# Graph attention on one core: the sent half attended in one go, the statistics behind the mask half, and GpSimd's subtraction in halves

## Chip, core and metric

The kernel runs on one core of a Trainium2 chip. The metric is device time in microseconds of one launch, the median of several runs. A profiled execution adds a trace of every instruction of the engines: TensorE (PE; its weight loads are PEld), VectorE (DVE), ScalarE (ACT), GpSimd (POOL), SyncE (SP), and of the DMA queues.

## What is computed

Dense masked attention with 4096 nodes, 128 features and two heads of 64, then a projection, a leaky ReLU, a residual and a layer norm:

```
q = (x @ Wq).reshape(N, HEADS, DH)      # N = 4096, HEADS = 2, DH = 64; k and v alike
scores = jnp.einsum('nhd,mhd->hnm', q * SCALE, k)
scores = jnp.where(adj[None, :, :] > 0, scores, NEG_INF)
attn = jax.nn.softmax(scores, axis=-1)
sat = jnp.einsum('hnm,mhd->nhd', attn, v).reshape(N, V_DIM)
out = concatenate([sat[:2048] @ weightr, sat[2048:] @ weightd]) + bias
return _layernorm(x + leaky_relu(out, 0.01))
```

The adjacency matrix is 4096 x 4096 int32, dense in memory.

## The kernel before

**Tiles and slots.** The 4096 query rows are 32 tiles of 128. One tile and one head are a unit; the units run in the order tile 0 head 0, tile 0 head 1, tile 1 head 0, and so on, 64 units. Each engine has its own program, written out by hand as a list of calls in slots: a slot is the work that an engine does while one unit is current. Four slots (two tiles, both heads) make a `pair`, 16 pairs in all. The first and last pairs are written out; the middle ones are passes of a loop on each engine (VectorE and ScalarE: pairs 2 to 14, 13 passes, 26 tiles; GpSimd: 2 to 13; TensorE and SyncE: 1 to 14). Every engine runs its list in order, and semaphores tie them together. All values go in two parts, a float16 value and a float16 remainder ("hi" and "lo"), so that matmuls keep nearly float32 precision.

**A unit's way.** A unit has 4096 key columns, taken as four score blocks of 1024.
- `score` (TensorE, L665) makes one block, four matmuls, in a double buffer in PSUM. `mask_max` (VectorE, L499; `take(0)` to `take(3)` in a slot) adds the mask, writes the block to `rows` in SBUF and keeps the row maximum. A score may start when the take two before it is over.
- `top_of` (L506), then ScalarE's `shift_of` (L384) and `exps` (L391) make exponentials in `rows`, first of the columns 2048 to 4095 (the sent half), then of 0 to 2047 (the turned half).
- The turned half goes through TensorE: `turn` (L675) transposes 1024 columns into PSUM, ScalarE copies them to `p_hi` (L397), VectorE subtracts to get `p_lo` (L510), and `attend_turned` (L681, L682) multiplies with v. `turn` waits for the exponentials and for the `p_lo` before it.
- The sent half goes through the DMA engines: GpSimd's `upper_send` casts it to `d_parts` (L302), `lower_send` subtracts (L307), SyncE's `send` issues a transposing DMA (L227) from `d_parts` to `dt_parts`, and TensorE's `attend_sent` (L681, L682, 16 blocks of 128 keys) multiplies it with v. In slot u, GpSimd works on unit u + 1 and `attend_sent` on unit u - 1. take(1) of unit u may write over the sent columns only when the subtraction of the same head is over.
- The adjacency matrix is loaded by GpSimd (`load_adj`, L296, half a tile in each slot) and made into a mask by VectorE's `mask_half` (L486), one half in each slot. In h = 0 slots the mask half is the one that take(1) of the same slot needs (`masked`), since the blocks are taken in the order 0, 2, 3, 1.
- The end of a tile: `slope` and `leaky` (L519, L525), GpSimd's `add_x` (L320) makes the residual, `statistics`, `mean_variance`, `add_eps` (L530, L534, L538) in the h = 0 slot two tiles later, GpSimd's power (L326), `offset_of` (L544) and ScalarE's `normalise` (L415).

In a loop, VectorE and GpSimd wait for some semaphores through register values (`wait_apart`), and a few register instructions stand between a wait and the instruction behind it.

## Time and profile before

| | |
|---|---|
| median of 3 runs | 626.91 us (624.42 to 627.44) |
| the profiled execution | 624.86 us, of which the trace's span is 623.0 us |
| busy: PE, DVE, ACT, POOL | 582.8, 554.7, 463.9, 453.5 us |
| granted TensorE clock, mean | 0.994 of full speed |

Busy times of TensorE are those of pipelined matmuls, whose records overlap; a busy TensorE is not one at its peak. A matmul group's start-to-start distance tells what it really occupies. The DMA share is the mean share of the core's 16 DMA engines that had a packet under way; packets overlap, so it can be over 1.

### The profile page before, as it was taken

The page shows a single profiled execution, that of the slowest core. Times are in us where ns is not written, and L with a number is a line of the kernel's source. Part 1 is how long each engine was busy: PE and PEld are TensorE (multiplying, and loading weights), DVE is VectorE, ACT ScalarE, POOL GpSimd, SP SyncE. Part 2 cuts the span into 40 slices and gives each one's busy share as a digit, 9 for nine tenths or more (in the row PEclk, how much of TensorE's full clock was granted, in tenths as well). Part 3 has the DMA queues.
Part 4 walks back from the last instruction along what each step waited for, and adds up shares of the span by engine and source line. Part 5 has one row for each costly group of instructions (what it writes and reads, how often), then busy time and mean ns, then how long its engine had stood idle before and what let it go on. Part 6 is the DMA issues. An engine that isn't in the chain of part 4 may idle for free.

```text
span 623.0 us, 18266 instructions
## 1 busy us (share of the span) xinstructions
PE 582.8 (94%) x6530; PEld 434.2 (70%) x6530; DVE 554.7 (89%) x1022; ACT 463.9 (74%) x599; POOL 453.5 (73%) x294
## 2 busy tenths in 40 slices
PE   6987999999999999999999999999999999999973
PEld 4454777777776777777777777777777777777763
DVE  4798999999999999999999999999999999999942
ACT  4556778787777787777777787878787877878771
POOL 1026877788778877787778777887788777877771
PEclk9998999999999999999999999999999999999998
DMA  7999999999999999999999999999999999999762
GB/s 183 210 216 210 178 185 172 191 190 186 193 171 181 178 193 177 180 188 182 187 173 182 178 192 175 180 186 190 181 172 181 189 182 175 189 184 186 124 126 58
DMA packets 285249, 111.39 MB, mean 179 GB/s; under 512 B 266800, under 2 KB 275760, under 8 KB 284720
## 3 DMA queue, kind: packets, MB, share of 16 engines
q1 hardware_dynamic: 276448, 77.61, 65.5%
q0 software_dynamic: 8784, 33.56, 34.1%
q8 instruction: 10, 0.16, 0.1%
q14 instruction: 7, 0.06, 0.0%
HBM read 69.73 MB, written 2.10 MB: 115 GB/s over the span
## 4 chain that ended last, share of the span: by engine, by line
PE 47%; DVE 18%; issue 16%; DMA 9%; ACT 4%; POOL 3%; DVEq 2%; SPq 1%; POOLq 0%; ACTq 0%
PE ps L665 19%; PE ps L675 9%; DVE rows L499 9%; PE ps L681 8%; DMA dt_parts<-d_parts 4%; PE ps L682 4%; DVE p_lo L510 3%; DVE mask L486 3%; POOL d_parts L307 3%; DMA q_lo<-dt_parts 2%; PE ps L710 2%; ACT rows L391 2%; DMA mask<-in_adj_dram 1%; DMA x_rows<-in_x_dram 1%; DVE active L525 1%
## 5 line engine op out<-in xcount | busy, mean ns | idle before, releaser
L499 DVE CUSTOM_DVE_ANT_0 rows<-ps,mask 128x1024 f32<-128x1024 f32 x256 | 307.1, 1218 | 32.7 <-PE ps L675 17.6
L391 ACT ACTIVATE rows<-rows,shift,exp_scale 128x2048 f32<-128x2048 f32 x128 | 268.5, 2098 | 0.0
L307 POOL TENSOR_TENSOR d_parts<-rows,d_parts 128x2048 f16<-128x2048 f32 x64 | 262.2, 4097 | 1.8
L302 POOL CAST d_parts<-rows 128x2048 f16<-128x2048 f32 x64 | 121.2, 1894 | 121.9 <-ACT rows L391 107.7
L397 ACT CAST p_hi<-ps 128x1024 f16<-128x1024 f32 x128 | 128.4, 1003 | 55.5 <-PE ps L675 55.4
L665 PE MATMUL ps<-k_split,q_hi 128*128 128x512 f16 x512 | 153.3, 381 | 15.1 <-DVE maxes L499 14.9
L510 DVE TENSOR_TENSOR p_lo<-ps,p_hi 128x1024 f16<-128x1024 f32 x128 | 155.7, 1217 | 8.0 <-ACT p_hi L397 7.9
L665 PE MATMUL ps<-k_split,q_lo 128*128 128x512 f16 x512 | 152.7, 380 | 0.0
L675 PEld LDWEIGHTS ps<-ident,rows 128*128 128x128 f32 x1024 | 113.7, 141 | 45.2 <-DVE p_lo L510 21.4
L675 PE MATMUL ps<-ident,rows 128*128 128x128 f32 x1024 | 136.6, 277 | 6.7 <-ACT rows L391 3.7
L681 PE MATMUL ps<-v_split,dt_parts 128*128 128x128 f16 x1024 | 103.8, 220 | 1.4 <-DMA dt_parts<-d_parts 1.4
L681 PE MATMUL ps<-v_split,p_hi 128*128 128x128 f16 x1024 | 103.9, 220 | 0.8 <-DVE active L525 0.8
L682 PE MATMUL ps<-v_split,p_lo 128*128 128x64 f16 x1024 | 100.6, 193 | 0.0
L682 PE MATMUL ps<-v_split,dt_parts 128*128 128x64 f16 x1024 | 100.5, 193 | 0.0
L681 PEld LDWEIGHTS ps<-v_split,dt_parts 128*128 128x128 f16 x1024 | 90.2, 98 | 9.2 <-DMA dt_parts<-d_parts 2.0
L681 PEld LDWEIGHTS ps<-v_split,p_hi 128*128 128x128 f16 x1024 | 90.3, 98 | 8.2 <-DVE p_lo L510 1.0
L682 PEld LDWEIGHTS ps<-v_split,p_lo 128*128 128x128 f16 x1024 | 88.6, 98 | 7.9
L682 PEld LDWEIGHTS ps<-v_split,dt_parts 128*128 128x128 f16 x1024 | 88.6, 98 | 7.9
L665 PEld LDWEIGHTS ps<-k_split,q_lo 128*128 (+1 forms) x512 | 50.2, 98 | 60.9 <-issue 0.5
L384 ACT ACTIVATE shift<-top,neg_scale 128x1 f32<-128x1 f32 x64 | 18.4, 288 | 46.2 <-DVE top L506 46.2
L665 PEld LDWEIGHTS ps<-k_split,q_hi 128*128 (+1 forms) x512 | 34.7, 98 | 22.8 <-DVE maxes L499 21.0
L486 DVE TENSOR_SCALAR mask<-x_cols 128x2048 bf16<-128x2048 bf16 x58 | 39.9, 688 | 0.0
(65 smaller groups left out, 411.6 us busy)
## 6 DMA issues: line engine op xcount, KB each, us to landing
x_cols<-in_adj_dram POOLq DMA_DIRECT2D x58, 512.0 KB, 6.8
mask<-in_adj_dram POOLq DMA_DIRECT2D x3, 1024.0 KB, 8.8
x_rows<-in_x_dram SPq DMA_DIRECT2D x4, 512.0 KB, 5.8
out_dram<-normed SPq DMA_DIRECT2D x32, 64.0 KB, 5.9
q_hi<-dt_parts SPq DMA_DIRECT2D x4, 256.0 KB, 11.7
q_lo<-dt_parts SPq DMA_DIRECT2D x4, 256.0 KB, 13.8
dt_parts<-d_parts SPq DMA_TRANSPOSE x64, 8.6
q_hi<-dt_parts SPq DMA_DIRECT2D x4, 192.0 KB, 5.2
```

What stands on the lines that cost most here:

```text
L302: nc.gpsimd.tensor_copy(d_parts[:, h, 0, :], rows[:, h, SEND_COLS]).then_inc(send_hi_ready, 1)
L307: nc.gpsimd.tensor_tensor(d_parts[:, h, 1, :], rows[:, h, SEND_COLS], d_parts[:, h, 0, :], ALU.subtract)\
L384: nc.scalar.activation(shift[:, h:h + 1], top[:, h:h + 1], ACT.Copy, bias=LIFT, scale=neg_scale[:, :])\
L391: nc.scalar.activation(rows[:, h, c], rows[:, h, c], ACT.Exp, bias=shift[:, h:h + 1], scale=exp_scale[:, :], accum_out=sums[:, par, h, par ...
L397: nc.scalar.copy(p_hi[:, s % 4, :], turned_probs).then_inc(hi_ready, 1)
L486: nc.vector.tensor_scalar(mask[:, par, c], src, 0.0, MASKED, ALU.is_le, ALU.mult).then_inc(masked, 1)
L499: nc.vector.tensor_tensor_reduce(out=rows[:, h, c], in0=wide_scores(par), in1=mask[:, tile_par, c], scale=1.0, scalar=2 * MASKED, op0=ALU. ...
L510: nc.vector.tensor_tensor(p_lo[:, s % 4, :], turned_probs, p_hi[:, s % 4, :], ALU.subtract)\
L665: last = nc.tensor.matmul(wide_scores(par)[:, i * CHUNK:(i + 1) * CHUNK], q[:, h, tile_cols], k_split[:, h, c], start=q is q_hi, stop=q is ...
L675: last = nc.tensor.transpose(turned_probs[:, b * P:(b + 1) * P], rows[:, h, c], ident[:, :])
L681: nc.tensor.matmul(ps[:, SAT + h, 0:2 * DH], hi, v, start=start, stop=False, skip_group_check=True)
L682: return nc.tensor.matmul(ps[:, SAT + h, 0:DH], lo, v[:, 0:DH], start=False, stop=stop, skip_group_check=True)
```

## The change

There are three edits.

1. VectorE: in an h = 0 slot `statistics` moves from behind take(2) to behind the mask half, ahead of take(1).
2. TensorE: `attend_sent` does its 16 blocks in one go, ahead of the score `ahead(3)`; before, eight stood ahead of it and eight behind it.
3. GpSimd: `lower_send` does the subtraction in two instructions of 1024 columns; the load of the adjacency half is issued between them, where before it was issued between the cast and the subtraction.

```diff
-            def lower_send(unit, h, tile):
-
-                wait_apart(pool, send_hi_ready, unit + 1)
-                nc.gpsimd.tensor_tensor(d_parts[:, h, 1, :], rows[:, h, SEND_COLS], d_parts[:, h, 0, :], ALU.subtract)\
-                  .then_inc(send_lo_ready, 1)
+            def lower_send(unit, h, part):
+
+                if part == 0:
+                    wait_apart(pool, send_hi_ready, unit + 1)
+                c = slice(part * HALF // 2, (part + 1) * HALF // 2)
+                sub = nc.gpsimd.tensor_tensor(d_parts[:, h, 1, c], rows[:, h, SEND_COLS][:, c], d_parts[:, h, 0, c],
+                                              ALU.subtract)
+                if part == 1:
+                    sub.then_inc(send_lo_ready, 1)
...
                         upper_send(unit + 1, 1 - h, tile + h)
+                        lower_send(unit + 1, 1 - h, 0)
                     if h == 0 and not (first and r == 0) and not last:
                         load_adj(tile + 2, 1)
                     elif h == 1 and not (last or (isinstance(p, int) and p == PAIRS - 2 and r == 1)):
                         load_adj(tile + 3, 0)
                     if not (last and k == 3):
-                        lower_send(unit + 1, 1 - h, tile + h)
+                        lower_send(unit + 1, 1 - h, 1)
...
                     if h == 1:
                         invert_sums(tile, r)
+                    elif not first:
+                        statistics(tile - 2, r)
                     take(1)
                     take(2)
-                    if h == 0 and not first:
-                        statistics(tile - 2, r)
-                    elif h == 1 and not (first and r == 0):
+                    if h == 1 and not (first and r == 0):
                         slope(tile - 1)
...
-            def attend_sent(unit, h, tile, half):
-                if half == 0:
-                    pe.wait_ge(sent[h], 16 * (tile + 1))
-                for b in range(half * HBLOCKS // 2, (half + 1) * HBLOCKS // 2):
+            def attend_sent(unit, h, tile):
+                pe.wait_ge(sent[h], 16 * (tile + 1))
+                for b in range(HBLOCKS):
                     last = weigh(h, HBLOCKS + b, dt_parts[:, h, 0, b, :], dt_parts[:, h, 1, b, :], False,
                                  b == HBLOCKS - 1)
-                if half == 1:
-                    last.then_inc(attended_send, 1)
+                last.then_inc(attended_send, 1)
...
                     if begun:
-                        attend_sent(unit - 1, 1 - h, tile - 1 + h, 0)
+                        attend_sent(unit - 1, 1 - h, tile - 1 + h)
                     ahead(3)
-                    if begun:
-                        attend_sent(unit - 1, 1 - h, tile - 1 + h, 1)
```

Line numbers behind the first edit are larger after the change: VectorE's mask half is L492, its takes L505, the statistics L536; GpSimd's subtraction is L309.

VectorE, the first h = 0 slot of a pass of its loop, from the mask half on, before (names with a REGISTER_ALU are register instructions that carry a wait):

```order
L486 TENSOR_SCALAR mask<-x_cols 128x2048 [waits adj_loaded1]
L491 REGISTER_ALU
L496 REGISTER_ALU [waits masked]
L177 REGISTER_ALU [waits send_lo_ready]
L499 ISA rows,maxes<-ps,mask 128x1024 [waits scored]
L499 ISA maxes 128x1
L177 REGISTER_ALU
L499 ISA rows,maxes<-ps,mask 128x1024 [waits scored]
L499 ISA maxes 128x1
L530 BN_STATS stats<-resid 128x6 [waits resid_ready]
L509 REGISTER_ALU
L510 TENSOR_TENSOR p_lo<-ps,p_hi 128x1024 [waits hi_ready]
```

And after:

```order
L492 TENSOR_SCALAR mask<-x_cols 128x2048 [waits adj_loaded1]
L536 BN_STATS stats<-resid 128x6 [waits resid_ready]
L497 REGISTER_ALU
L502 REGISTER_ALU [waits masked]
L177 REGISTER_ALU [waits send_lo_ready]
L505 ISA rows,maxes<-ps,mask 128x1024 [waits scored]
L505 ISA maxes 128x1
L177 REGISTER_ALU
L505 ISA rows,maxes<-ps,mask 128x1024 [waits scored]
L505 ISA maxes 128x1
L515 REGISTER_ALU
L516 TENSOR_TENSOR p_lo<-ps,p_hi 128x1024 [waits hi_ready]
```

The statistics stand ahead of the wait for `masked`, and nothing but a register instruction is left between the second take and the subtraction.

GpSimd, a slot of its loop, before:

```order
L302 CAST d_parts<-rows 128x2048 [waits sent0]
L177 ISA
L296 ISA [waits masked]
L296 DMA x_cols<-in_adj_dram 128x2048
L307 TENSOR_TENSOR d_parts<-rows,d_parts 128x2048 [waits send_hi_ready]
L313 TENSOR_TENSOR total<-sums 128x2 [waits probs_turn]
```

And after:

```order
L302 CAST d_parts<-rows 128x2048 [waits sent0]
L309 TENSOR_TENSOR d_parts<-rows,d_parts 128x1024 [waits send_hi_ready]
L177 ISA
L296 ISA [waits masked]
L296 DMA x_cols<-in_adj_dram 128x2048
L309 TENSOR_TENSOR d_parts<-rows,d_parts 128x1024
L317 TENSOR_TENSOR total<-sums 128x2 [waits probs_turn]
```

The load and its wait for `masked` stand behind half of the subtraction, and the wait for the cast is no longer covered by the issue of the load.

## Rows read from the trace of the kernel before

**Rows 1.** Stretches: busy us (count) of each engine, TensorE clock, DMA share, GB/s.

```profile
130.00:560.00 430.00, 420.02 (x4878) 315.58 (x4877) 402.54 (x757) 337.31 (x440) 343.77 (x222) 1.00 1.04 183
```

**Rows 2.** Waits from 200 to 500 us: waiting <- releaser: total us, times, longest.

```profile
DVE rows L499 <- PE ps L675: 8.9, 17, 0.8
...
PE ps L665 <- DVE maxes L499: 6.2, 17, 0.4
DVE rows L499 <- DVE mask L486: 5.4, 17, 0.4
```

**Rows 3.** Timeline of VectorE, 311 to 324 us: start, us, instruction, [idle before].

```profile
312.35 1.22 DVE L499 CUSTOM_DVE_ANT_0 rows<-ps,mask 128x1024 f32<-128x1024 f32 x1
...
314.21 1.22 DVE L499 CUSTOM_DVE_ANT_0 rows<-ps,mask 128x1024 f32<-128x1024 f32 x1 [0.32 <-PE ps L675]
...
316.57 0.68 DVE L486 TENSOR_SCALAR mask<-x_cols 128x2048 bf16<-128x2048 bf16 x1
317.53 1.23 DVE L499 CUSTOM_DVE_ANT_0 rows<-ps,mask 128x1024 f32<-128x1024 f32 x1 [0.27 <-DVE mask L486]
...
318.68 1.22 DVE L499 CUSTOM_DVE_ANT_0 rows<-ps,mask 128x1024 f32<-128x1024 f32 x1
...
319.82 0.29 DVE L530 BATCH_NORM_STATS2 stats<-resid 128x6 f32<-128x128 f32 x1
320.03 1.21 DVE L510 TENSOR_TENSOR p_lo<-ps,p_hi 128x1024 f16<-128x1024 f32 x1
```

**Rows 4.** Timeline of TensorE, 310 to 321 us.

```profile
310.83 0.59 PE L665 MATMUL ps<-k_split,q_lo 128*128 128x512 f16 x2
...
312.81 1.05 PE L675 MATMUL ps<-ident,rows 128*128 128x128 f32 x8
...
318.31 0.19 PE L682 MATMUL ps<-v_split,dt_parts 128*128 128x64 f16 x1
318.82 0.60 PE L665 MATMUL ps<-k_split,q_hi 128*128 128x512 f16 x2 [0.31 <-DVE maxes L499]
...
320.37 0.60 PE L665 MATMUL ps<-k_split,q_hi 128*128 128x512 f16 x2
```

**Rows 5.** Timeline of GpSimd, 315 to 325 us.

```profile
315.56 0.46 POOL L320 TENSOR_TENSOR resid<-active,x_rows 128x128 f32<-128x128 f32 x1
317.75 1.89 POOL L302 CAST d_parts<-rows 128x2048 f16<-128x2048 f32 x1 [1.73 <-ACT rows L391]
319.58 0.58 POOL L296 DMA_DIRECT2D x_cols<-in_adj_dram  x1
320.18 4.09 POOL L307 TENSOR_TENSOR d_parts<-rows,d_parts 128x2048 f16<-128x2048 f32 x1
```

**Rows 6.** Timeline of ScalarE, 318 to 321 us.

```profile
318.84 2.10 ACT L391 ACTIVATE rows<-rows,shift,exp_scale 128x2048 f32<-128x2048 f32 x1
320.84 0.19 ACT L391 ACTIVATION_READ_ACCUMULATOR rows<-rows,shift,exp_scale 128x1 f32 x1
```

**Rows 7.** Timeline of GpSimd in the last pair, where no adjacency load is left.

```profile
573.17 1.89 POOL L302 CAST d_parts<-rows 128x2048 f16<-128x2048 f32 x1 [1.48 <-ACT rows L391]
575.14 4.09 POOL L307 TENSOR_TENSOR d_parts<-rows,d_parts 128x2048 f16<-128x2048 f32 x1
```

**Rows 8.** Issue to landing: transposes 200 to 500 us, adjacency loads there, transposes 60 to 120 us.

```profile
DMA to landing us min/median/max: 6.7/8.6/9.0
...
DMA to landing us min/median/max: 5.9/6.8/7.7
...
DMA to landing us min/median/max: 7.0/9.1/11.3
```

**Rows 9.** Timeline near the start, rows of three engines.

```profile
87.22 0.99 DVE L486 TENSOR_SCALAR mask<-x_cols 128x2048 bf16<-128x2048 bf16 x1
...
98.68 0.23 PE L681 MATMUL ps<-v_split,dt_parts 128*128 128x128 f16 x1 [0.64 <-DMA dt_parts<-d_parts]
...
105.24 0.68 DVE L486 TENSOR_SCALAR mask<-x_cols 128x2048 bf16<-128x2048 bf16 x1
105.26 0.97 POOL L320 TENSOR_TENSOR resid<-active,x_rows 128x128 f32<-128x128 f32 x1
```

More of the change, by code:

```diff
@@ L346, in _ @@
             lower_send(0, 0, 0)
+            lower_send(0, 0, 1)
             def pair(p, last):
@@ L808, in _ @@
             attend_turned(2 * UNITS - 1, 2 * UNITS - 1, UNITS - 1, TILES - 1, 1)
-            attend_sent(UNITS - 1, 1, TILES - 1, 0)
-            attend_sent(UNITS - 1, 1, TILES - 1, 1)
+            attend_sent(UNITS - 1, 1, TILES - 1)
             turn_sat(TILES - 1)
```

## The prediction

> **What bounds the kernel now.** I read four views. First the table of stretches: in the long middle of the run TensorE, VectorE and the DMA engines are all nearly full, with VectorE 402.5 us busy of 430 and the DMA share at 1.04 [rows 1]. Shares do not name the bound, and the waits must. In 300 us of that middle, each of the following occurs 17 times, once for each tile, so a tile takes 300 / 17 = 17.6 us: VectorE waits 0.52 us for a transposition on TensorE, TensorE waits 0.36 us for a masked maximum, and VectorE waits 0.32 us for its own mask [rows 2]. GpSimd, ScalarE and the transposing DMAs do not appear as waited for by TensorE or VectorE there.
>
> Second, the order of time on VectorE in one h = 0 slot [rows 3]. take(0) starts at 314.21, the mask half at 316.57 and ends at 317.25, take(1) starts only at 317.53, although nothing else is queued: it waits for that mask half. Then take(2) at 318.68, the statistics at 319.82, and the subtraction p_lo at 320.03. The reader should see two things: a hole of 0.28 us behind the mask, and a small instruction that costs 0.21 us (319.82 to 320.03) in front of p_lo, where VectorE is otherwise without a gap.
>
> Third, TensorE in the same slot [rows 4]. The first half of the sent attention starts its last block at 318.31, then TensorE is idle until take(1) lets the score at 318.82 go. The second half runs from about 319.69 (318.82 + 0.87 for a score's four matmuls) to the next score at 320.37, 0.68 us for eight blocks. Score and transposition follow; the transposition needs p_lo, which ends at 320.03 + 1.21 = 321.24. The scores before it end at 320.37 + 0.87 = 321.24 too. So in this slot TensorE and VectorE arrive together. From there TensorE has no hole until its transposition of the h = 1 slot, for which VectorE waits (0.32 us ahead of 314.21 [rows 3]). **The cycle of a tile** is: take(1) of h = 0, take(2), statistics, p_lo, TensorE through the h = 1 slot, take(0), p_lo, mask, hole, take(1). What is taken from this cycle is gained once for each tile.
>
> **Statistics behind the mask half.** The instruction takes 0.29 us. Behind the mask it starts 317.17 to 317.25 and ends 317.46 to 317.54; take(1) started at 317.53 anyway [rows 3]. So it costs 0 to 0.01 us there, covered by the wait for the mask, and its 0.21 us in front of p_lo go. If the cover were gone (if take(1) began to count only behind the statistics), it would cost 0.21 us, that is, nothing would be gained. It needs GpSimd's residual, which ends at 315.56 + 0.46 = 316.02 [rows 5], 1.1 us early. There are 30 statistics in the main part; 26 lie in the 13 passes of VectorE's loop. The four in passes written out have no such hole, and I give them zero.
>
> **Sent attention in one go.** No instruction is added. In an h = 0 slot the second 0.68 us goes into TensorE's idle time: the block after 318.31 ends the first half at about 318.35, the second half then ends at 319.03, the score starts at 319.03 instead of 318.82 and ends at 319.90, and the next one waits for take(2) (318.68 + 1.22 = 319.90, say 319.96) and ends at 320.82, 0.42 us earlier than now. Without this, TensorE would still end its scores at 321.24 and eat the whole 0.21 us of VectorE; with it, p_lo at 321.03 decides. One more input is there at 321.03: the exponentials that the transposition reads, 320.84 + 0.19 [rows 6]. So three arrivals meet, and 0.21 us is also the most that can be gained; a faster VectorE alone would give no more. In h = 1 slots the score ahead of take(3) moves back by 0.68 us. Now its last pair is started at 310.83 and over at 311.42; with everything 0.21 earlier that becomes 311.89, against a take(3) due at 312.35 - 0.21 = 312.14 [rows 3, 4]. It fits with 0.25 us, if the path from the score to the take costs less than that. Its bounds: 0 (hidden), and 0.1 us if it costs as much as from the last transposition to take(0), 312.81 + 1.05 to 314.21 = 0.35 us. That would be 26 x 0.1 = 2.6 us given back. I take 0, since the take's other waits are long over.
>
> **GpSimd in halves.** Now cast start to subtraction start is 2.43 us with the adjacency load between (317.75 to 320.18 [rows 5]), and 1.97 without it (573.17 to 575.14 [rows 7]). A half subtraction is not in the trace: below, half of 4.09 = 2.05 us; above, the line through the 128-column residual (0.46) and 4.09 gives 2.15. The issue takes 0.60 (319.58 to 320.18). New sum 1.97 + 2.15 + 0.60 + 2.15 = 6.87 against 2.43 + 4.09 = 6.52: 0.35 us later, or 0.15 with the lower value. I take 0.3. Nobody waits for it in the middle: take(1) needs the subtraction that ended at 315.56, 2 us before; the statistics have 1.1 us; GpSimd itself idles before each cast. After the last pair's final subtraction the run does follow it, so 0.2 us is lost at the end.
>
> **The adjacency load moves behind the first half**, some 2.3 us later. It lands 6.8 us (at most 7.7) after its issue and is used a tile later, so it has over 5 us left. The transposing DMA, issued after the subtraction, lands 8.6 us later, at most 9.0 [rows 8]; its result is used 11 us after the subtraction at the earliest (it ends at 320.18 + 4.09 = 324.27 [rows 5], and the sent attention that now starts 0.7 before 318.31 is at 335.3 a tile later). That leaves 2 us for 0.3. Near the start it is otherwise: landings of up to 11.3 us [rows 8], and TensorE waits 0.64 us for one at 98.68 [rows 9]. There the adjacency load is issued while a transposing DMA moves data. Issued later it stays out of it: I count -0.6 us, with ends +0.6 (a statistics that meets its residual late: the one at 105.26 took 0.97 us and ended 0.3 behind its mask [rows 9]) and -2.
>
> **Sum.** 26 x 0.21 = -5.5; start -0.6; end +0.2: -5.9 us. The profiled execution took 624.86 us with a span of 623.0; the median shown is 626.91, 2.05 higher, and the three runs spread over 3 us. So 619.0 for such an execution and **621.0** for the median.
>
> **Rivals.** (a) *Nothing is gained* because the DMA engines set the pace: share 1.04 [rows 1]. Then each 0.2 us saved comes back as a wait for a landing. For it: the share. Against: no wait for dt_parts in the middle [rows 2], and the share near 1 counts packets that queue. Also in this case: the hole does not cover the statistics. Time 625 to 628, say 626.5. (b) *Slower, by GpSimd meeting VectorE's mask.* The mask takes 0.68 us in the middle but took 0.99 at 87.22 [rows 3, 9], when GpSimd was at work beside it. In the middle each mask starts in a GpSimd pause: residual over at 316.02, mask at 316.57. My 0.3 leaves 0.25 us of 0.55. From 0.55 on, every second h = 0 slot, 13 in all, pays 0.31 and loses its 0.21: -5.9 + 13 x 0.52 = +0.9, 627.8. From about 0.85 on, where the other masks are reached, 52 masks pay 0.31: 26 x 0.62 = 16.1 less 5.9, 637. (c) *More is gained*: the start loses its waits for landings altogether, 2 us more, 619.
>
> By the Trainium skill (GPSIMD Engine Reference, Specifications), GpSimd shares its SBUF interfaces with VectorE and contends with instructions in a two-port mode or with two SBUF inputs. By that rule the overlap in (b) is what must not happen, and any lengthening of GpSimd's chain speaks against this change; the 0.99 against 0.68 us agrees with it.
>
> **How the numbers follow.** Forecast 0.62 (618.5 to 624); (a) 0.18; (b) 0.14, of which 0.06 stays within half a per cent; (c) 0.06. Half a per cent, 3.1 us, is about what a measurement of this kernel can tell from no change. Faster 0.68, same 0.24, slower 0.08. The range from 618.3 to 627.5 takes in the forecast and (a), 0.8 together, and leaves out the rest. The forecast alone would be 618.5 to 624, its upper end with 2.6 us given back.
>
> **What the changed profile would show.** Right: the wait for the mask before take(1) is shorter or gone, take(2) is followed by p_lo at once, the distance from tile to tile falls from 17.6 to 17.4 us, TensorE's wait for maxes moves from the first to the second score, a subtraction half takes 2.1 us, masks stay at 0.68, and no wait for a landing at 98. Wrong: the statistics stand in front of an equally long hole (a); masks of 0.9 us or a wait for the residual (b); take(3) waiting for its score in h = 1 slots; TensorE waiting for dt_parts.

## The result, and the profile after

The changed kernel takes 623.15 us (median of 16 runs, 620.88 to 625.13) against 626.19 us of the kernel before (16 runs, 624.21 to 631.25). The ratio is 0.9945 with a 95% interval of 0.9928 to 0.9963: 3.4 us faster. The forecast was 621.0, a gain of 5.9. Ratios, here and below, are of fast runs alone; one run in the slower state is left out of them in each of two experiments (630.35 us with the one go in h = 0 slots only, 629.6 us with the small statistics).

The profiled execution took 625.13 us, which is the longest of the 16. From its page (busy time, share of the span, instructions):

```profile
PE 587.6 (94%) x6530; PEld 432.6 (70%) x6530; DVE 556.2 (89%) x1022; ACT 464.1 (75%) x599; POOL 471.6 (76%) x358
```

GpSimd has 64 instructions more and is 18 us busier than in the kernel before (453.5 us). The halves are 12 us of it (the subtractions take 274.5 us for 262.2); 6 us are `inverse_deviation`, the power instruction, which takes 0.76 us in the mean for 0.56 (see rival (b) below). The waits from 200 to 500 us (waiting <- releaser: total us, times, longest), to be held against [rows 2]:

```profile
PEld ps L681 <- DVE p_lo L516: 15.9, 34, 0.6
...
PEld ps L671 <- issue: 9.3, 17, 0.6
DVE rows L505 <- PE ps L681: 8.9, 17, 0.8
```

VectorE's wait for its mask (5.4 us, 17 times) and TensorE's wait for the first masked maximum (6.2 us, 17 times) are gone from the list. TensorE now waits ahead of the second score instead; its weight load stands in the list with 9.3 us and "issue". VectorE's wait for the transposition is there as before, 8.9 us, 17 times. VectorE in an h = 0 slot (start, us, instruction, [idle before]), to be held against [rows 3]:

```profile
299.89 0.68 DVE L492 TENSOR_SCALAR mask<-x_cols 128x2048 bf16<-128x2048 bf16 x1
300.49 0.29 DVE L536 BATCH_NORM_STATS2 stats<-resid 128x6 f32<-128x128 f32 x1
300.94 1.22 DVE L505 CUSTOM_DVE_ANT_0 rows<-ps,mask 128x1024 f32<-128x1024 f32 x1 [0.16 <-issue]
...
302.09 1.22 DVE L505 CUSTOM_DVE_ANT_0 rows<-ps,mask 128x1024 f32<-128x1024 f32 x1
...
303.23 1.22 DVE L516 TENSOR_TENSOR p_lo<-ps,p_hi 128x1024 f16<-128x1024 f32 x1
```

From the mask to take(1) are 1.05 us in this slot and 0.95 in the next h = 0 slot (317.22 to 318.17). The kernel before has the same two distances in turn, 1.05 (299.05 to 300.10) and 0.96 (316.57 to 317.53). So the statistics fit behind the mask, and p_lo follows take(2) at once. GpSimd, to be held against [rows 5]:

```profile
309.71 1.89 POOL L302 CAST d_parts<-rows 128x2048 f16<-128x2048 f32 x1 [1.45 <-ACT rows L397]
311.78 2.15 POOL L309 TENSOR_TENSOR d_parts<-rows,d_parts 128x1024 f16<-128x1024 f32 x1 [0.18 <-POOL d_parts L302]
313.86 0.59 POOL L296 DMA_DIRECT2D x_cols<-in_adj_dram  x1
314.48 2.15 POOL L309 TENSOR_TENSOR d_parts<-rows,d_parts 128x1024 f16<-128x1024 f32 x1
316.58 0.46 POOL L324 TENSOR_TENSOR resid<-active,x_rows 128x128 f32<-128x128 f32 x1
```

The chain from the start of the cast to the start of the residual is 6.87 us, against 6.48 to 6.50 before, counted in the same way (317.75 to 324.23).

**Where the time went.** To compare traces I use the starts of take(0), one for each unit. Units are counted from the third one (0 to 61), as in the expectations below. Four stretches add up to the span: the start up to unit 0, the run-in to unit 12, the 22 tiles from unit 12 to 56, and the end behind unit 56. These are worked out from the timeline of VectorE, with the difference to the kernel before in brackets:

| profiled execution | to unit 0 | 0 to 12 | us per tile, 12 to 56 | behind 56 | span |
|---|---|---|---|---|---|
| before | 50.6 | 105.0 | 17.641 | 79.29 | 623.0 |
| after | 52.5 (+1.9) | 105.3 (+0.3) | 17.470 (-0.171) | 79.85 (+0.56) | 622.0 |

A tile is 0.17 us shorter, not 0.21, and the end is 0.56 us longer, although three of the shorter slots lie in it: at the last take(0), unit 61, the changed kernel was 0.45 us ahead of where unit 56 had put it, and behind it loses 1.01. The 1.9 us at the very start need an explanation of their own (last experiment).

### The profile page after: what moved, and what is told of

Its sections match the earlier page's. It is cut to its first block, busy times and chain, and to the rows that moved or that the text cites. A ratio compares the mean times of both kernels' runs of the same rounds, so it can differ in the third digit from the quotient of the medians.

```text
span 622.0 us, 18330 instructions
## 1 busy us (share of the span) xinstructions
PE 587.6 (94%) x6530; PEld 432.6 (70%) x6530; DVE 556.2 (89%) x1022; ACT 464.1 (75%) x599; POOL 471.6 (76%) x358
## 4 chain that ended last, share of the span: by engine, by line
PE 38%; issue 21%; DVE 18%; DMA 10%; POOL 7%; ACT 2%; SPq 2%; DVEq 1%; POOLq 0%
PE ps L671 13%; PE ps L681 9%; DVE rows L505 8%; PE ps L687 8%; POOL d_parts L309 5%; DMA dt_parts<-d_parts 5%; DVE p_lo L516 5%; PE ps L688 4%; DMA q_lo<-dt_parts 2%; PE ps L714 2%; ACT rows L397 2%; DMA mask<-in_adj_dram 1%; SPq L262 1%; POOL x_cols L296 1%; DMA x_rows<-in_x_dram 1%
## 5 line engine op out<-in xcount | busy, mean ns | idle before, releaser
L505 DVE CUSTOM_DVE_ANT_0 rows<-ps,mask 128x1024 f32<-128x1024 f32 x256 | 307.4, 1219 | 27.7 <-PE ps L681 15.4
L309 POOL TENSOR_TENSOR d_parts<-rows,d_parts 128x1024 f16<-128x1024 f32 x128 | 274.5, 2146 | 11.2 <-POOL d_parts L302 8.6
L687 PE MATMUL ps<-v_split,dt_parts 128*128 128x128 f16 x1024 | 95.7, 220 | 2.3 <-DMA dt_parts<-d_parts 2.3
L688 PE MATMUL ps<-v_split,dt_parts 128*128 128x64 f16 x1024 | 93.9, 193 | 0.0
L687 PEld LDWEIGHTS ps<-v_split,dt_parts 128*128 128x128 f16 x1024 | 88.7, 98 | 2.9 <-DMA dt_parts<-d_parts 2.9
L688 PEld LDWEIGHTS ps<-v_split,dt_parts 128*128 128x128 f16 x1024 | 87.8, 98 | 0.7
L671 PEld LDWEIGHTS ps<-k_split,q_hi 128*128 (+1 forms) x512 | 37.3, 98 | 31.1 <-issue 14.4
L492 DVE TENSOR_SCALAR mask<-x_cols 128x2048 bf16<-128x2048 bf16 x58 | 39.8, 686 | 0.0
```

Source lines behind the costliest of these rows:

```text
L309: sub = nc.gpsimd.tensor_tensor(d_parts[:, h, 1, c], rows[:, h, SEND_COLS][:, c], d_parts[:, h, 0, c], ALU.subtract)
L492: nc.vector.tensor_scalar(mask[:, par, c], src, 0.0, MASKED, ALU.is_le, ALU.mult).then_inc(masked, 1)
L505: nc.vector.tensor_tensor_reduce(out=rows[:, h, c], in0=wide_scores(par), in1=mask[:, tile_par, c], scale=1.0, scalar=2 * MASKED, op0=ALU. ...
L671: last = nc.tensor.matmul(wide_scores(par)[:, i * CHUNK:(i + 1) * CHUNK], q[:, h, tile_cols], k_split[:, h, c], start=q is q_hi, stop=q is ...
L687: nc.tensor.matmul(ps[:, SAT + h, 0:2 * DH], hi, v, start=start, stop=False, skip_group_check=True)
L688: return nc.tensor.matmul(ps[:, SAT + h, 0:DH], lo, v[:, 0:DH], start=False, stop=stop, skip_group_check=True)
```

## Experiments

### Each edit alone

My first theory was the prediction's: statistics alone gain nothing, since TensorE would take the 0.21 us of VectorE, and only together with the sent attention in one go is anything gained. The rival: the statistics gain it alone. The first kernel is the statistics' edit alone:

```diff
+                    elif not first:
+                        statistics(tile - 2, r)
                     take(1)
                     take(2)
-                    if h == 0 and not first:
-                        statistics(tile - 2, r)
```

> The statistics moved behind the mask half, nothing else. Theory A (three arrivals meet ahead of TensorE's transposition in the h = 0 slot: its own scores, p_lo and the exponentials): without the sent attention in one go TensorE's scores still end where they did, so nearly nothing is gained, 0 to -1.0 us against before; tile distance 17.64 us or little under it. Theory B (VectorE alone sets the pace): the whole 0.17 to 0.21 us of each of 26 tiles is gained here already, -4.5 us.

620.59 us (12 runs) against 625.94, ratio 0.9936 (0.9914 to 0.9959). A tile takes 17.447 us, 0.194 less than before and 0.023 less than in the changed kernel. The prediction's condition, that TensorE must be shortened too, falls.

The second is the sent attention in one go, alone:

```diff
                         attend_sent(unit - 1, 1 - h, tile - 1 + h, 0)
-                    ahead(3)
-                    if begun:
                         attend_sent(unit - 1, 1 - h, tile - 1 + h, 1)
+                    ahead(3)
```

> The sent attention in one go, nothing else. Theory A: TensorE waits shorter for the first maximum and longer for p_lo, no gain, 0 us; in one h = 1 slot of four the take(3) can wait 0.04 us for its score, so up to +0.5 us. Theory C (TensorE's idle time ahead of the score is what bounds the tile): the gain is here, -4 us or more.

Ratio 1.0018 (0.9995 to 1.0042), 17.639 us per tile, end behind unit 56 +0.40 us. It gains nothing anywhere, and costs in the end. The third is GpSimd's two changes without the others (its part of the diff ahead of the prediction):

> GpSimd's subtraction in halves with the adjacency load between them, nothing else. Theory A: nobody waits for GpSimd in the middle, tile distance unchanged at 17.64 us, and start and end lose 0.3 to 1.2 us. Theory D (the load out of the transposing DMA's way is worth something): landings of 6.9 instead of 8.6 us and a shorter start, -1 to -2 us.

Ratio 1.0006 (0.9989 to 1.0023), 17.639 us per tile, end +0.46 us. The fourth is the first two diffs together:

> Both edits of VectorE and TensorE, without GpSimd's. Theory A: the whole gain of the middle, tile distance 17.47 us, without the loss at start and end: -4.5 to -5.5 us against before, so 1 to 2 us under the changed kernel (621 to 622 us). Theory D: GpSimd's edit is needed for part of the gain, so this one is slower than the changed kernel (over 623.2 us).

620.80 us (6 runs), ratio 0.9936 (0.9911 to 0.9960), 17.466 us per tile, end +0.07. It has the changed kernel's tile to 0.004 us.

**Why TensorE gave way.** TensorE in the kernel before, in the slot of [rows 3, 4], matmuls and then the weight load of the transposition:

```profile
320.80 0.59 PE L665 MATMUL ps<-k_split,q_lo 128*128 128x512 f16 x2
321.29 1.09 PE L675 MATMUL ps<-ident,rows 128*128 128x128 f32 x8
322.22 0.22 PE L681 MATMUL ps<-v_split,p_hi 128*128 128x128 f16 x1
...
321.29 0.86 PEld L675 LDWEIGHTS ps<-ident,rows 128*128 128x128 f32 x8 [0.38 <-DVE p_lo L510]
```

And with the statistics' edit alone:

```profile
301.83 0.59 PE L665 MATMUL ps<-k_split,q_lo 128*128 128x512 f16 x2
302.26 1.04 PE L675 MATMUL ps<-ident,rows 128*128 128x128 f32 x8
303.13 0.22 PE L681 MATMUL ps<-v_split,p_hi 128*128 128x128 f16 x1
...
302.12 0.94 PEld L675 LDWEIGHTS ps<-ident,rows 128*128 128x128 f32 x8 [0.19 <-DVE p_lo L510]
```

From the score's last matmuls to what follows the transposition are 1.42 us before (320.80 to 322.22) and 1.30 now. Two things are in it. Before, the transposition started 0.06 us behind the end of the score (320.80 + 0.43 = 321.23). And its eight matmuls took 0.93 us where here they take 0.87: the first weight load waited for p_lo and started with the first matmul. When p_lo comes earlier, this weight load runs under the score (302.12), and both go. That is 0.12 us in this slot. A loop's pass has two tiles, and in the h = 0 slot of the other tile only the hole of 0.06 us goes: the weight load there still starts only 0.01 us ahead of the matmuls, and the transposition takes 0.93 us as before.

The rest was slack at the place where VectorE next waits for TensorE, the take(0) behind an h = 1 slot. Such a take(0) in the kernel before (the transposition from the timeline, the other lines from the chain that ended last; L645 is the loop statement of VectorE):

```profile
294.96 1.05 PE L675 MATMUL ps<-ident,rows 128*128 128x128 f32 x8
...
295.96 0.06 DVEq L645
296.28 0.09 DVEq L645
...
296.77 0.76 DVE rows L499
```

The waits list puts this take(0) down to the transposition, but between the passes of its loop VectorE has its own loop instructions to do. This take(0) starts 2.29 us behind take(3) in the kernel before, 2.29 with the statistics alone and 2.30 in the changed kernel, while its distance from the transposition goes from 1.81 to 1.67 and 1.79 us. So VectorE itself sets it. Inside a pass it is otherwise. There take(0) starts 1.40 us behind the start of its transposition (312.81 to 314.21 [rows 3, 4]), and with the statistics' edit alone:

```profile
311.15 1.05 PE L675 MATMUL ps<-ident,rows 128*128 128x128 f32 x8
...
312.49 1.22 DVE L499 CUSTOM_DVE_ANT_0 rows<-ps,mask 128x1024 f32<-128x1024 f32 x1 [0.34 <-PE ps L675]
```

These 1.34 us are found again in each of the four other kernels below that have the statistics' edit and not the one go, and no kernel has less, so here TensorE decides, and before it had 1.40 - 1.34 = 0.06 us of slack. At the turn of the loop it had 1.81 - 1.34 = 0.47. The two tiles of a pass bear this out: the one that ends inside the pass gets 0.17 us shorter (17.44 to 17.27), which is the 0.12 and the 0.06, and the one that ends with the turn 0.22 us (17.84 to 17.62), VectorE's whole gain. Their mean is the 0.194.

### What the hole behind the mask holds

The prediction covers the statistics by the wait for the mask, with hardly anything to spare. A second statistics instruction, into a tile that nobody reads, tries it:

```diff
                     elif not first:
                         statistics(tile - 2, r)
+                        if not last:
+                            nc.vector.bn_stats(spare[:, :], resid[:, r, :])
```

> The statistics behind the mask half alone (as in e1_stats), and a second statistics instruction of the same form behind the first, into a spare tile that nobody reads. Cover theory: the wait for the mask hides one such instruction (0.29 us in a hole of 0.28 to 0.36 us) and no second one, so the second costs 0.1 to 0.2 us in each of 26 tiles: tile distance 17.55 to 17.65 us against 17.447 of e1_stats, 3 to 5 us more in all. If the hole is long enough for both, or VectorE does not set the pace any more, the distance stays at 17.45.

621.20 us (3 runs), ratio 0.9919 (0.9892 to 0.9947), 17.456 us per tile: the second one costs 0.009 us per tile, not 0.1 to 0.2. VectorE in one slot of it:

```profile
298.25 0.68 DVE L487 TENSOR_SCALAR mask<-x_cols 128x2048 bf16<-128x2048 bf16 x1
298.85 0.28 DVE L531 BATCH_NORM_STATS2 stats<-resid 128x6 f32<-128x128 f32 x1
299.05 0.27 DVE L628 BATCH_NORM_STATS2 spare<-resid 128x6 f32<-128x128 f32 x1
299.29 1.22 DVE L500 CUSTOM_DVE_ANT_0 rows<-ps,mask 128x1024 f32<-128x1024 f32 x1
```

The hole has to be read from start to start. The next instruction can start 0.60 us after the mask, although the mask is listed with 0.68, and the take starts 0.96 to 1.05 after it. So the room is 0.36 to 0.45 us, and an instruction whose successor starts 0.20 us later takes only 0.20 of it. The counterpart makes the statistics small, 8 of 128 columns, so that its layer norm is not that of the reference:

```diff
-                nc.vector.bn_stats(stats[:, :], resid[:, par, :]).then_inc(stats_ready, 1)
+                nc.vector.bn_stats(stats[:, :], resid[:, par, 0:8]).then_inc(stats_ready, 1)
```

> As e1_stats, with the statistics over 8 columns instead of 128 (its output is used as before, so the layer norm is left wrong): a shorter instruction behind the mask half. Cover theory: it costs nothing there as it is, so shortening it gains nothing: tile distance 17.447 us as in e1_stats. If take(1) is still held up by it, 0.05 to 0.2 us less for each tile.

619.64 us (3 runs), ratio 0.9895 (0.9860 to 0.9929). The tile is 17.447 us, to the last digit that of the whole statistics. The median is 1 us lower, but the trace has its span, 0.7 us shorter, shortened in the run-in (104.0 us from unit 0 to 12, against 104.7), where every kernel scatters; none of it is in the 22 tiles. The instruction is free where it stands now.

If two fit, the mean and variance might too, and leave their place behind take(3):

```diff
                     elif not first:
                         statistics(tile - 2, r)
+                        mean_variance(tile - 2, r)
...
                     take(3)
-                    if h == 0 and not first:
-                        mean_variance(tile - 2, r)
-                    elif h == 1 and not first:
+                    if h == 1 and not first:
                         offset_of(tile - 2, r)
```

> Statistics behind the mask half, and behind them the mean and variance, which now stand behind take(3). The hole behind the mask holds a second statistics instruction for about 0.01 us per tile. If it holds the aggregation too (theory: it waits for the statistics by a semaphore of its own engine, 0.2 to 0.3 us after them, so it starts about 1.1 us after the mask's start and pushes take(1) from +0.96 to +1.2), it costs 0.2 us in the hole and gives back its 0.1 to 0.2 behind take(3) only if VectorE sets the pace there: tile 17.44 to 17.65. Rival: take(1) does not move, and the tile falls by what it took behind take(3), 0.1 us or more, to 17.35 or less; then this is the better kernel, ratio 0.989 to 0.991.

633.19 us (6 runs), ratio 1.0116 (1.0089 to 1.0143): slower, 17.905 us per tile, 0.46 more than with the statistics alone. The theory had the sign, and half of the size. VectorE there:

```profile
302.94 0.68 DVE L486 TENSOR_SCALAR mask<-x_cols 128x2048 bf16<-128x2048 bf16 x1
303.54 0.28 DVE L530 BATCH_NORM_STATS2 stats<-resid 128x6 f32<-128x128 f32 x1
303.97 0.18 DVE L534 BATCH_NORM_AGGREGATE moments<-stats 128x2 f32<-128x6 f32 x1
304.40 1.22 DVE L499 CUSTOM_DVE_ANT_0 rows<-ps,mask 128x1024 f32<-128x1024 f32 x1 [0.25 <-issue]
...
307.83 1.22 DVE L499 CUSTOM_DVE_ANT_0 rows<-ps,mask 128x1024 f32<-128x1024 f32 x1
...
309.20 0.16 DVE L506 TENSOR_REDUCE top<-maxes 128x1 f32<-128x4 f32 x1
```

Here the mask is followed by take(1) after 1.46 us. The aggregation waits for the statistics by a semaphore of its own engine and starts 0.43 us behind them (the unwaiting second statistics started 0.20 behind), and take(1) another 0.43 later. So the hole is filled for nothing only by what waits for nothing recent. And nothing came back behind take(3): from take(3) to the next take(0) are 1.87 us here and 1.87 with the aggregation standing there. `top_of` waits for the maximum of take(3), again VectorE's own last instruction, and starts 1.37 us behind take(3) here (307.83 to 309.20) as well as in the kernel before, where the aggregation stands between the two (303.72 to 305.09). So its old place had been a hole of the same kind, which hid it for nothing.

### Do the DMA engines set the pace?

Rival (a) of the prediction. The kernel with the statistics' edit, and the loop's adjacency loads cut from 2048 columns to 256, so that most of the mask is left over from earlier tiles:

```diff
-                cols = slice(part * HALF, (part + 1) * HALF)
-                pool.dma_start(adj_land[:, part, :], adj_tiles[:, t, cols]).then_inc(adj_loaded[part], 16)
+                n = HALF if isinstance(t, int) else 256
+                cols = slice(part * HALF, part * HALF + n)
+                pool.dma_start(adj_land[:, part, 0:n], adj_tiles[:, t, cols]).then_inc(adj_loaded[part], 16)
```

> As e1_stats, with each adjacency load of the loop's passes cut from 2048 to 256 columns (the rest of the mask is left from earlier tiles): an eighth of the bytes of that queue. DMA theory (the DMA engines, with a share near 1, set the pace): the tile gets shorter, by up to 2 x 3 us. My theory (VectorE's chain sets it): tile distance 17.45 us as in e1_stats, transposing DMAs land in 7 us or less, and the DMA share falls to about 0.65.

620.94 us (3 runs), ratio 0.9916 (0.9886 to 0.9945), 17.447 us per tile, the same as with the whole loads. Its stretch from 130 to 560 us (busy us and count of each engine, clock, DMA share, GB/s), to be held against [rows 1]:

```profile
130.00:560.00 430.00, 422.15 (x4933) 320.69 (x4931) 406.72 (x764) 341.16 (x445) 347.52 (x223) 1.00 0.73 133
```

The DMA share is 0.73 instead of 1.04 and the transposes land after 7.3 us (median) instead of 8.8, and not 0.01 us of a tile follows. Rival (a) is refuted by this, and not only by the gain.

### The sent attention in one go: where it costs

One go in h = 0 slots only, halves in h = 1, with the statistics' edit:

```diff
                         attend_sent(unit - 1, 1 - h, tile - 1 + h, 0)
+                    if begun and h == 0:
+                        attend_sent(unit - 1, 1 - h, tile - 1 + h, 1)
                     ahead(3)
-                    if begun:
+                    if begun and h == 1:
                         attend_sent(unit - 1, 1 - h, tile - 1 + h, 1)
```

> Statistics behind the mask half, and the sent attention in one go only in the slots of head half 0; in those of head half 1 it stays in halves around the score ahead of take(3). With it in one go in both, a tile took 17.466 us and every second slot of head half 1 took 9.09 to 9.10 us, against 17.447 and 9.06 with statistics alone: take(3) waited for its score. Theory: that wait is the whole price of the one-go attention, so here 9.06 us and 17.43 to 17.45 us per tile; if it also helps in head half 0 as the prediction had it, 17.42 or less. Rival: the price comes from the order in head half 0 (its scores come earlier and the transposition behind them waits for p_lo); then 17.466 stays. Ratio about 0.993 either way.

621.24 us (12 runs), ratio 0.9932 (0.9905 to 0.9959). The tile is 17.447 us and the h = 1 slot at the end of a pass 9.06 us, where one go in both gave 17.466 and 9.10. So all of the price, 0.02 us per tile, is take(3) of every second h = 1 slot: it starts 6.80 us behind take(0) instead of 6.76. In h = 0 slots the one go gives nothing: 17.447 is also the tile of the statistics alone. Here the first score no longer waits for its maxes, and what it gains is waited off by the transposition, for p_lo (15.9 us in 34 waits of the changed kernel, above; 9.6 us with the statistics alone).

The other cost of the one go is at the end, and the same mechanism. The last take(3) in the kernel before, TensorE and then VectorE:

```profile
592.37 0.59 PE L665 MATMUL ps<-k_split,q_lo 128*128 128x512 f16 x2
...
593.39 1.22 DVE L499 CUSTOM_DVE_ANT_0 rows<-ps,mask 128x1024 f32<-128x1024 f32 x1
```

With the one go as the only change:

```profile
593.18 0.60 PE L665 MATMUL ps<-k_split,q_lo 128*128 128x512 f16 x2
...
593.92 1.22 DVE L499 CUSTOM_DVE_ANT_0 rows<-ps,mask 128x1024 f32<-128x1024 f32 x1 [0.31 <-PE ps L665]
```

Counted from their last take(0) (586.65 and 586.78), the score is 0.68 us later, take(3) 0.40 later, and everything behind it stays 0.40 later to the end, for there is no further unit to hide it.

### GpSimd: the halves and the load's place

The subtraction in halves with the load still ahead of both:

```diff
                     if not (last and k == 3):
-                        lower_send(unit + 1, 1 - h, tile + h)
+                        lower_send(unit + 1, 1 - h, 0)
+                        lower_send(unit + 1, 1 - h, 1)
```

> The kernel before with GpSimd's subtraction in halves, the adjacency load still issued ahead of both. It separates the two halves of the GpSimd edit. With both, the middle stayed at 17.639 us per tile and the end from unit 56 on grew from 79.29 to 79.75 us. If the halves themselves cost that (my theory; the last pairs' two halves took 4.23 us where one piece took 4.09, and every later residual waits for them), the end is 79.6 to 79.8 us here too, ratio 1.000 to 1.001. If the place of the load costs it (rival), the end is 79.2 to 79.4 us. In either case 17.64 us per tile. The transposing loads in the middle should land 8.6 us after their issue as before, since the load's issue again stands ahead of the subtraction by a whole subtraction; with both edits it was 6.9.

Ratio 1.0019 (0.9997 to 1.0041), 17.640 us per tile, end +0.48 us: the halves cost the end, not the load's place. GpSimd in the end of the kernel before:

```profile
600.47 4.07 POOL L307 TENSOR_TENSOR d_parts<-rows,d_parts 128x2048 f16<-128x2048 f32 x1
...
615.90 0.45 POOL L320 TENSOR_TENSOR resid<-active,x_rows 128x128 f32<-128x128 f32 x1 [4.82 <-DVE active L525]
```

And with GpSimd's edits alone, VectorE's last `active` behind it:

```profile
601.14 4.22 POOL L309 TENSOR_TENSOR d_parts<-rows,d_parts 128x1024 f16<-128x1024 f32 x2
...
617.03 0.45 POOL L324 TENSOR_TENSOR resid<-active,x_rows 128x128 f32<-128x128 f32 x1 [5.28 <-DVE active L531]
...
616.28 0.29 DVE L531 TENSOR_TENSOR active<-ps,sloped 128x128 f32<-128x128 f32 x1
```

Two halves take 4.22 us for 4.07, and the last subtraction is followed by the rest of the run through its transposing DMA: 0.15 us. The other 0.31 us arise at the last residual. In the kernel before it starts 0.44 us behind the start of the `active` that it reads (615.46 to 615.90), with the halves 0.75 us (616.28 to 617.03), in all four traces with halves and in none without. The trace shows no instruction in between; what causes it is not shown.

The load's place alone: the whole subtraction, and the load behind it.

```diff
                     if not (last and k == 3):
                         upper_send(unit + 1, 1 - h, tile + h)
+                        lower_send(unit + 1, 1 - h, tile + h)
...
                         load_adj(tile + 3, 0)
-                    if not (last and k == 3):
-                        lower_send(unit + 1, 1 - h, tile + h)
```

> The kernel before with the adjacency load issued behind the whole subtraction of GpSimd, which stays one instruction. If the place of the load costs or gains anything, it shows here without the second instruction: tile distance 17.64 us unchanged in both theories. Theory A': the loss of e3_gpsimd at the end (79.75 against 79.29 us from unit 56 on) comes from the halves and is absent here, 0 to -1 us against before. Theory D': landings next to the load decide at the start, and a load still later moves the waits for landings elsewhere, +0.5 to +1.5 us.

630.15 us (11 runs) against 625.75, ratio 1.0063 (1.0041 to 1.0084): slower, with an unchanged tile (17.639 us) and an unchanged end. The profiled execution, whose 626.13 us are the lowest of the eleven, has lost 1.3 us of span and shows them in the start (run-in 106.5 us for 105.0). The median has lost 4.4 us; where the rest goes no trace shows. The place moves the landing of the transposing loads, issue to landing in us, from 200 to 500 us. Load behind the whole subtraction:

```profile
DMA to landing us min/median/max: 9.3/9.4/9.7
```

Load between the halves (the changed kernel):

```profile
DMA to landing us min/median/max: 6.7/6.8/7.3
```

Ahead of the subtraction it is 8.6 in one piece [rows 8] and 8.8 with the halves. In the middle nobody waits for it. Near the start somebody does, from 50 to 135 us (total us, times, longest). Kernel before:

```profile
PE ps L681 <- DMA dt_parts<-d_parts: 0.9, 2, 0.6
```

The changed kernel:

```profile
PE ps L687 <- DMA dt_parts<-d_parts: 1.6, 2, 1.0
```

TensorE waits longer, not less, and only GpSimd's own wait for these landings is shorter (8.6 us in all for 14.0). In a second execution of the changed kernel it is 2.2 us, with the halves alone 3.3, with GpSimd's two edits alone 1.4, with the load behind the whole subtraction 3.1. Without any edit of GpSimd's it is 0.3 with the statistics alone, 0.7 with the one go alone, 0.4 with both, and 1.3 with the small loads. The longest of these waits in the changed kernel:

```profile
126.45 0.23 PE L687 MATMUL ps<-v_split,dt_parts 128*128 128x128 f16 x1 [1.02 <-DMA dt_parts<-d_parts]
```

Its transposing load had taken 11.7 us. The run-in from unit 0 to 12 scatters by some 1 us between executions that should be alike (105.3 and 106.5 us in the two of the changed kernel), so the size of the start's loss stays open. Against the 105.0 us of the kernel before it is 0.3 and 1.5 us; against the 104.4 us of the kernel with the first two edits it is 1.0 and 2.2.

### The changed kernel once more

> The changed kernel once more, to read it beside the next three on the same chip. Its profiled execution had spent 1.9 us more before its first repeated unit than the others (52.51 us from the start of the span to take(0) of that unit, 50.3 to 51.1 in all others), where the granted clock of TensorE had fallen to half for 3.4 us at 23.6 us. If that was chance (my theory), it is gone now: 50.3 to 51.1 us, tile 17.47 us, span near 620, ratio 0.993 to 0.996. If the order of the changed kernel causes it (rival), it comes again: 52.5 us and a span of 622.

620.82 us (6 runs) against 625.78, ratio 0.9916 (0.9895 to 0.9937). The tile is 17.467 us and the end +0.54, as in the first execution, and unit 0 is back at 50.5 us, though the span, 621.1 us, is 1 us above what I expected: the run-in took 1.5 us more than before. The stretch from 22 to 27 us in the first execution (clock and DMA share are the numbers ahead of the last):

```profile
22.00:27.00 5.00, 3.68 (x5) 1.62 (x6) 3.19 (x5) 0.28 (x2) 0.93 (x1) 0.66 0.89 197
```

And in the second:

```profile
22.00:27.00 5.00, 4.02 (x10) 1.86 (x11) 3.69 (x5) 1.44 (x3) 0.93 (x1) 1.00 0.85 189
```

In the first the clock fell to its lower level, 1.2 GHz, for 3.4 us, after TensorE had been idle for 1.82 us ahead of a group of projections, for which it waited for VectorE. In the second execution this idle time was 1.66 us and the clock stayed; in the kernel before it was 1.48 us. The kernel with the halves alone has the fall again (1.97 us of idle time, unit 0 at 52.7 us). But the statistics alone also had 1.97 us of idle time there, the small statistics 1.96, and the clock stayed in both. So the length of this idle time does not decide it, and what does is not shown. Since the changed kernel shows the fall once and once not, it belongs to the execution; that GpSimd's edits make it more frequent is not excluded by two of them.

## Why the prediction was right or wrong

The sign and the main term were right: the statistics hide behind the mask, and the cycle of a tile shortens. The step on TensorE was not. The time, 623.15 us, lies in the range and in the forecast's own part of it (618.5 to 624). The range also takes in no change at all, so lying in it says little. The gain was 3.4 us for a forecast of 5.9; the second measurement, with a ratio of 0.9916, gives 5.3. By terms:

- **Statistics, 26 x 0.21 = -5.5.** Measured with this edit alone: 26 x 0.194 = -5.0. The cover held, and no kernel gained more per tile than the 0.21 us that the prediction called the most.
- **"Without this, TensorE would still end its scores at 321.24 and eat the whole 0.21 us".** This failed. The scores did stay where they were, counted from take(0), but the step took TensorE to have no slack from there to the next take(0). It had a hole of 0.06 us, in every second tile 0.06 us of a transposition slowed by its own wait for p_lo, and slack at take(0), 0.06 us in one tile and 0.47 in the other. The prediction's "0.52 us" that VectorE waits for a transposition is a mean of some 0.3 and some 0.8 us, and the longer wait is VectorE's own turn of its loop. The one go, which the prediction needed, gains nothing.
- **take(3) in h = 1 slots, bounds 0 to 0.1 us, taken as 0.** It is 0.04 us in every second such slot, 0.02 per tile, 26 x 0.02 = +0.5 (17.466 against 17.447). The value lay inside the bounds, and I chose the end.
- **The end, +0.2.** It is +1.0 behind the last take(0): 0.4 from the one go, which the prediction didn't price in the end at all, 0.46 to 0.48 from the halves, and 0.15 that come with the statistics alone, for which the prediction counted nothing outside the loop. The halves' price per subtraction was right (4.22 against 4.07 us, for 0.2 predicted), the residual behind it was not seen.
- **The start, -0.6, ends +0.6 and -2.** It did not come. The wait at 98.68 went, and another of 1.02 us at 126.45 came.
- **GpSimd's chain.** 6.87 us was predicted with the upper value and measured, but as a sum whose errors cancel: cast to subtraction 2.07 us for 1.97, the halves 2.08 and 2.10 for 2.15, the issue 0.62 for 0.60. No wait for it is listed in the middle.

The sum with the measured terms: 26 x 0.171 = -4.4, end +1.0, start not under 0: -3.4. The first measurement's ratio gives the same, but its medians differ by 3.0 us and the second measurement gives 5.3, so such a close fit is in part luck.

**Rival (a)** fell with the small loads and with the gain. **Rival (b)**, GpSimd meeting VectorE's mask, cost nothing, but the two did meet. In h = 0 slots the margin was thin: a residual ends at 316.58 + 0.46 = 317.04 and the next mask starts at 317.22 by the profile, so 0.18 us of the 0.55 were left, for 0.25 that the prediction had counted. In h = 1 slots, which it put off to a delay of 0.85 us, the power instruction had ended only 0.34 us ahead of the mask, and now it runs into it. The kernel before, and then the changed kernel:

```profile
324.38 0.56 POOL L326 TENSOR_TENSOR rstd<-moments,power 128x1 f32<-128x1 f32 x1
325.28 0.68 DVE L486 TENSOR_SCALAR mask<-x_cols 128x2048 bf16<-128x2048 bf16 x1
...
325.38 1.07 POOL L330 TENSOR_TENSOR rstd<-moments,power 128x1 f32<-128x1 f32 x1
325.73 0.69 DVE L492 TENSOR_SCALAR mask<-x_cols 128x2048 bf16<-128x2048 bf16 x1
```

From 130 to 560 us 12 of 25 power instructions overlap a mask and take 1.04 to 1.07 us instead of 0.56; the mask takes its 0.68 to 0.69 us all the same. So GpSimd paid, not VectorE, and nobody waited for it. The rule quoted in the prediction from the Trainium skill (GPSIMD Engine Reference, Specifications), that GpSimd and VectorE contend at their shared SBUF interfaces, agrees with this in that one of the two is slowed. Which one differs: at 87.22 us it was the mask (0.99 us [rows 9]), which is what the prediction priced, and here it is GpSimd. **Rival (c)** had the start gain; it lost if anything.

Of the signs listed: the wait for the mask, take(2) followed by p_lo, halves of 2.1 us, masks of 0.68, TensorE's wait moved to the second score and no wait at 98 came as said, the tile came as 17.47 for 17.4. Of the signs of being wrong two were there as well, small: take(3) waits for its score, and TensorE waits for dt_parts near the start.

**The best kernel** by the terms is the statistics' edit alone, or with the one go in h = 0 slots: 17.447 us per tile and an end of 79.0 to 79.1 us, against 17.47 and 79.85, 0.6 + 0.8 = 1.4 us better than the changed kernel. The ratios, 0.9936 and 0.9932 against 0.9945 and 0.9916 of the changed kernel's two measurements, cannot tell them apart.

## What to carry to other kernels

Where two engines arrive at the same time, don't conclude that both must be shortened: look at whether the waiting one is slowed by the wait itself, and whether it is still the last at the next place where the other waits for it, in each slot of the loop's pass; and try the cheaper edit alone. Put small instructions without a recent dependence behind one that the next instruction must wait for anyway, and read the room from start to start; a second waiting instruction opens a hole of its own. Price each edit also in the last unit, where nothing comes behind to hide it: here 1.0 of the 4.4 us were given back there, 0.85 of it by two edits that gained nothing in the loop.

## What the hardware showed that was not expected

- A transposition of eight 128 x 128 blocks on TensorE takes 0.93 us from start to the next instruction when its first weight load starts with its first matmul, 0.89 us when the load starts 0.04 us ahead, and 0.87 us when it starts 0.14 us ahead, under the work before it.
- What a wait of VectorE for its own last instruction costs, start to start, with the register instructions that stand in the loop between the two: mask to take 0.96 us, where an instruction without such a wait follows the mask after 0.60; statistics to aggregation 0.43, where one without follows after 0.20. So 0.23 to 0.36 us, more than some of the instructions themselves.
- The time that a transposing load takes to land depends on where in GpSimd's chain an unrelated 0.5 MB load is issued: 6.8, 8.6 or 9.4 us (between the halves, ahead of the subtraction, behind it), 7.3 with the load cut to an eighth.
- A power instruction of 128x1 on GpSimd takes 0.56 us by itself and 1.04 to 1.07 us where a mask half of VectorE runs beside it, which is not slowed (0.68 to 0.69 us).
- VectorE's turn of its loop takes 0.44 us more than the same place inside a pass (take(3) to take(0) 2.29 us against 1.85), and the waits list of the profile puts this down to the transposition.
- TensorE's clock fell to 1.2 GHz for 3.4 us at 23 us in two of the profiled executions and not in the others (all of them have such a fall between 43 and 55 us). It stood behind idle times of TensorE of 1.82 and 1.97 us, but two executions with idle times of 1.96 and 1.97 us did not show it. Those that did came to unit 0 some 2 us later; the changed kernel shows it in one of two.
